# A three-layer-norm decoder layer on one core: maxima, projections and stack transfers laid out anew over an attention step

## The chip, the core and the metric

The kernel runs on one core of a Trainium2 chip. The core has a matrix engine (TensorE, PE), three elementwise engines (VectorE or DVE, ScalarE or ACT, GpSimd or POOL), a queue engine that here only issues transfers (SyncE, SP), and 16 DMA engines. The engines run their own instruction streams and wait for each other by semaphores. The metric is the device time of one execution in microseconds (us). Before the change the median of 3 runs is 845.59 us (845.39 to 846.37).

## The reference

Four sequences of 512 tokens, 512 channels, float32.

```python
def _L0_attn_ref(x, w_qkv, b_qkv, w_o, b_o):      # 16 heads of 32
    qkv = x @ w_qkv + b_qkv                        # then split into q, k, v per head
    q = q * cos + rotate_half(q) * sin             # rotary position tables
    k = k * cos + rotate_half(k) * sin
    logits = jnp.einsum('bhqd,bhkd->bhqk', q, k) / math.sqrt(hd)
    logits = jnp.where(causal, logits, -9e15)
    attn = jnp.einsum('bhqk,bhkd->bhqd', softmax(logits), v)
    return attn @ w_o + b_o

x = _layernorm(x + attention(x))
x = _layernorm(x + gated layer with the matrix ctx[e] of the token's own expert e, 4 experts)
x = _layernorm(x + relu(x @ W_up.T) @ W_down.T + sum(softmax(top 2 gates)) * (x @ W_expert))
```

The change touches the first of the three lines, the attention part, alone.

## The kernel before

**Steps.** The 16 heads stand in 4 groups of 4 heads (GH = 4). A step `s = 4 b + g` handles one group of one of the 4 sequences ("batches" b). The code counts g from 1 to 4 in a hardware loop over b = 0, 1, 2: g = 1, 2, 3 are the groups 1 to 3 of batch b, and g = 4 is group 0 of the next batch. Step 0 stands ahead of the loop, steps 13 to 15 behind it. What comes after the attention, the expert part, starts some 512 us into the span.

**Split precision.** A product that must be exact to float32 is three products: every operand is a high part of reduced precision and a low rest (`three`, lines 441 to 445).

**What a step does.** Each engine's `run_step` walks through 16 units u, one for each (key tile, head). In a unit TensorE makes one block of transposed scores (`score_exp`, line 534), and ScalarE takes its exponential (`exp_scores`, line 779). Behind the exponentials of a key tile GpSimd masks the diagonal blocks of its four heads (`diagonal`, line 922), and TensorE multiplies by v and by ones (`weighted`, line 547), for the sums and the denominators. Around this, a step prepares later ones:

- Maxima of the next step. TensorE makes the scores the other way round (`score_max`, line 512, 12 of them, m = 0 to 11, three per head), VectorE adds the mask and takes the row maximum (`maximum`, line 1051). Two banks of PSUM take turns, so product m waits until maximum m - 2 was read. When all 12 are there, `negate` (1057, 1059) writes the negated maxima, TensorE transposes them (`aux_transposes`, line 522), and ScalarE copies them into the stack as extra rows (`aux_rows`, line 767). Without these rows the next step's first score product can't start.
- q, k and v of the step after the next. TensorE projects q and k in halves (`project`) and v in halves (`project_v`); ScalarE adds the bias (`projected`, line 750), VectorE swaps halves of heads (`swapped`, line 1030), GpSimd multiplies by the two tables (`turned`, line 916, two products each for q and k), VectorE adds (`rotated`, line 1036), ScalarE rounds (`stack_hi`, line 761), and VectorE takes the rest (`rotated_lo`, line 1042). SP then copies high and low parts into the stacks `qstack` and `kstack`, three copies of 32 rows each per head and operand (`stack_rows`, line 372, 24 transfers a step). It may do so once the step that still uses the stack has issued its last product of that head.
- x of the next batch is transposed in g = 1 (`x_transposes`, line 474, then `x_hi`, line 745, and `x_lo`, line 1024). The output projection of the finished batch runs in g = 4 (`out_project`), VectorE adds the residual and takes the statistics (`add_residual`, lines 1087 and 1089, then `moments`, 1098), GpSimd computes the inverse roots (`rows_out`, lines 933 to 937), VectorE scales the rows (`normalize_rows`, line 1103) and GpSimd writes them out by token position (`row_out`, line 927). The residual's bias is added on GpSimd (`residual`, line 958).
- The finished step's sums are divided by their denominators on VectorE in unit 0 (`normalize`, lines 1068 to 1075), rounded on ScalarE in unit 1 (`attn_round`, line 789), the rest taken in unit 2 (`attn_rest`, line 1079).

**What sets the order.** Nothing is planned at run time. In which unit each of these pieces stands is written by hand, in tables and in the `if u in ...` lines of every engine's `run_step`; the engines carry them out in that order. `A_STEPS` lists the uses of the two banks `ringA` in a batch, from which the semaphore counts are worked out.

```python
PROJECT_UNIT = {0: (0, 0), 1: (0, 1), 2: (1, 0), 3: (1, 1), 5: (2, 0), 7: (2, 1)}   # unit: (q k v, half)
MAX_UNIT = (4, 4, 5, 5, 6, 6, 7, 7, 8, 9, 10, 11)                                  # of maximum m
FILL_UNIT = 10                                                                     # x, or output projection
```

In the last batch `matrix_transposes`, `matrix_hi` and `matrix_lo` (lines 566, 785, 1115) prepare the expert matrices in the units, and SP loads these matrices behind its stack transfers (lines 411 to 423).

## Time and profile before

| | |
|---|---|
| median of 3 runs | 845.59 us |
| profiled execution | 845.55 us, of which the span from first to last instruction 843.8 |
| mean granted TensorE clock | 0.953 |
| TensorE busy | 730.4 us (87%) |
| VectorE busy | 524.3 us (62%) |
| ScalarE busy | 306.5 us (36%) |
| GpSimd busy | 223.5 us (26%) |
| VectorE waiting for ScalarE, `swapped` (line 1030) | 41.6 us in 32 waits |
| TensorE's weight loads waiting for VectorE at `score_max` (line 512) | 53.5 us in 72 waits |
| ScalarE waiting for the auxiliary transposes (line 767) | 29.2 us in 16 waits |

Busy time is the time in which an engine carries out an instruction. A wait is put down to the instruction whose semaphore came last. TensorE's products overlap: each is listed with about 0.17 us of latency on top of the time after which the next can start, so work on TensorE is best read from start to start.

### The profile page before, as it was taken

The page shows a single profiled execution, that of the slowest core. Times are in us where ns is not written, and L with a number is a line of the kernel's source. Part 1 is how long each engine was busy: PE and PEld are TensorE (multiplying, and loading weights), DVE is VectorE, ACT ScalarE, POOL GpSimd, SP SyncE. Part 2 cuts the span into 40 slices and gives each one's busy share as a digit, 9 for nine tenths or more (in the row PEclk, how much of TensorE's full clock was granted, in tenths as well). Part 3 has the DMA queues.
Part 4 walks back from the last instruction along what each step waited for, and adds up shares of the span by engine and source line. Part 5 has one row for each costly group of instructions (what it writes and reads, how often), then busy time and mean ns, then how long its engine had stood idle before and what let it go on. Part 6 is the DMA issues. An engine that isn't in the chain of part 4 may idle for free.

```text
span 843.8 us, 14605 instructions
## 1 busy us (share of the span) xinstructions
PE 730.4 (87%) x4404; PEld 562.5 (67%) x4405; DVE 524.3 (62%) x1349; ACT 306.5 (36%) x599; POOL 223.5 (26%) x280
## 2 busy tenths in 40 slices
PE   4768989898888997988997783799999999999994
PEld 3635666566655675666664462588888888888884
DVE  3767855676766657566777553366666666666663
ACT  3324445433544425445246622122222222222221
POOL 0503223334153323352151313011111111121111
PEclk9959999999999999899999996799999999999998
DMA  8349633214142331532144512001001011011010
GB/s 246 102 103 267 165 83 95 58 41 127 47 153 51 74 89 50 162 75 66 37 149 107 218 51 75 12 24 32 29 25 37 25 37 37 25 37 37 25 38 3
DMA packets 44408, 65.73 MB, mean 78 GB/s; under 512 B 14280, under 2 KB 16328, under 8 KB 44369
## 3 DMA queue, kind: packets, MB, share of 16 engines
q1 hardware_dynamic: 39840, 56.87, 24.2%
q0 software_dynamic: 2800, 8.43, 2.7%
q10 hardware_dynamic: 1728, 0.01, 0.1%
q8 instruction: 13, 0.21, 0.1%
q14 instruction: 27, 0.21, 0.1%
HBM read 26.43 MB, written 14.46 MB: 48 GB/s over the span
## 4 chain that ended last, share of the span: by engine, by line
PE 74%; DVE 12%; issue 5%; ACT 4%; DMA 3%; SPq 1%; POOL 1%; DVEq 0%; POOLq 0%; ACTq 0%
PE A L443 11%; PE A L444 10%; PE A L445 10%; PE B L512 6%; PE num L547 5%; PE B L661 4%; PE den L547 4%; PE C L534 3%; DVE B L1051 3%; PE num L443 2%; PE num L445 2%; PE num L444 2%; PE C L445 2%; PE C L443 2%; PE C L444 2%
## 5 line engine op out<-in xcount | busy, mean ns | idle before, releaser
L443 PE MATMUL A<-arena 128*128 128x512 f32 (+2 forms) x472 | 178.9, 379 | 7.2 <-DVE arena L1277 2.9
L444 PE MATMUL A<-arena 128*128 128x512 f32 (+2 forms) x472 | 174.7, 370 | 0.0
L445 PE MATMUL A<-arena 128*128 128x512 f32 (+2 forms) x472 | 173.9, 368 | 0.0
L1051 DVE CUSTOM_DVE_ANT_0 B<-B,cst 128x128 f32<-128x128 f32 (+3 forms) x256 | 120.7, 511 | 20.5 <-PE B L512 20.1
L443 PEld LDWEIGHTS A<-arena 128*128 128x128 f32 x472 | 91.7, 194 | 24.8 <-issue 5.0
L512 PE MATMUL B<-arena 96*128 96x256 f32 (+2 forms) x256 | 76.7, 371 | 33.4 <-DVE mx L1051 32.6
L1277 DVE TENSOR_TENSOR arena<-B,arena 128x512 fp32r<-128x512 f32 x77 | 53.0, 688 | 80.0 <-ACT arena L865 80.0
L445 PEld LDWEIGHTS A<-arena 128*128 128x128 f32 x472 | 91.5, 194 | 15.1
L444 PEld LDWEIGHTS A<-arena 128*128 128x128 f32 x472 | 91.8, 195 | 13.5
L534 PE MATMUL C<-arena 128*128 128x256 f32 (+2 forms) x256 | 88.2, 363 | 5.0 <-ACT probsA L779 3.9
L916 POOL TENSOR_TENSOR rope<-rope,cst 128x512 f32<-128x512 f32 x64 | 81.8, 1307 | 26.2 <-DVE rope L1030 26.2
L779 ACT ACTIVATE probsA<-C 128x512 f32<-128x512 f32 (+1 forms) x128 | 62.2, 492 | 66.9 <-PE C L534 66.2
L779 ACT ACTIVATE probsB<-C 128x384 f32<-128x384 f32 (+1 forms) x128 | 48.3, 385 | 102.2 <-PE C L534 102.0
L512 PEld LDWEIGHTS B<-arena 96*128 96x128 f32 x256 | 44.2, 196 | 55.1 <-DVE mx L1051 53.5
L922 POOL TENSOR_SCALAR_AFFINE_SELECT probsA<-probsA 128x512 f32<-128x512 f32 x32 | 24.5, 764 | 199.3 <-ACT probsA L779 195.0
L534 PEld LDWEIGHTS C<-arena 128*128 128x128 f32 x256 | 48.5, 191 | 36.2 <-issue 21.1
L865 ACT CAST arena<-B 128x512 fp32r<-128x512 f32 x77 | 44.7, 580 | 57.4 <-PE B L661 57.4
L998 POOL TENSOR_SCALAR var<-mv 128x1 f32<-128x1 f32 x38 | 8.5, 224 | 193.2 <-DVE mv L1291 193.2
L443 PE MATMUL C<-arena 128*128 128x260 f32 x152 | 45.9, 302 | 0.0
L922 POOL TENSOR_SCALAR_AFFINE_SELECT probsB<-probsB 128x512 f32<-128x512 f32 x32 | 20.3, 634 | 91.1 <-ACT probsB L779 91.1
L445 PE MATMUL C<-arena 128*128 128x260 f32 x152 | 43.0, 283 | 0.0
L444 PE MATMUL C<-arena 128*128 128x260 f32 x152 | 42.8, 281 | 0.0
(153 smaller groups left out, 1310.8 us busy)
## 6 DMA issues: line engine op xcount, KB each, us to landing
arena<-rope SPq DMA_DIRECT2D x384, 64.0 KB, 2.0
probsB<-sorted_rows SPq DMA_DIRECT2D x20, 256.5 KB, 2.7
sorted_rows<-ybuf SPq DMA_DIRECT2D x20, 256.0 KB, 4.2
x_in<-in_x_dram SPq DMA_DIRECT2D x4, 1024.0 KB, 6.7
rows<-in_x_dram SPq DMA_DIRECT2D x4, 1024.0 KB, 7.1
x_in<-in_ctx_dram SPq DMA_DIRECT2D x2, 1024.0 KB, 7.8
rope<-in_ctx_dram SPq DMA_DIRECT2D x2, 1024.0 KB, 8.8
probsA<-in_L_attn_w_qkv_dram SPq DMA_DIRECT2D x2, 768.0 KB, 8.0
```

What stands on the lines that cost most here:

```text
L443: pe.matmul(o, l_hi, r_hi, start=first, stop=False)
L444: pe.matmul(o, l_hi, r_lo, start=False, stop=False)
L445: return pe.matmul(o, l_lo, r_hi, start=False, stop=last)
L512: mm = pe.matmul(ringB[m % 2][:, i * 2 * P:i * 2 * P + w], qstack[g % 2][0:AUXROW, h, qt * P:(qt + 1) * P], kstack[g % 2][0:AUXROW, h, 0:w ...
L534: pe.matmul(ringC[nC_odd(nC_score, s, g, j)][:, 0:w], kstack[g % 2][:, h, kt * P:(kt + 1) * P], qstack[g % 2][:, h, S - w:S], start=True, ...
L547: mm = pe.matmul(o[h * HD:(h + 1) * HD, kt * P:S], lhs, probs[:, h, 0:w], start=(kt == 0), stop=(kt == TT - 1))
L779: act.activation(probs[:, h, 0:w], ringC[nC_odd(nC_score, s, g, j)][:, off:off + w], ACT.Exp, scale=SCALE).then_inc(c_read, 1)
L865: act.copy(dst, ringB[odd][:].rearrange("p (k t) -> p k t", k=KT)).then_inc(t_hi, 1)
L916: pool.tensor_tensor(a, a, table, ALU.mult).then_inc(rope_mul, 1)
L922: pool.affine_select(out=probs[:, :, 0:P], in_=probs[:, :, 0:P], compare_op=ALU.is_ge, fill=zero, base=0, pattern=[[0, GH], [1, P]], chann ...
L1051: a = dve.tensor_tensor_reduce(scores, scores, mask[:, S - w:S], 1.0, -3.0e38, ALU.add, ALU.max, mx[:, qt, h:h + 1])
L1277: dve.tensor_tensor(lo, ringB[odd][:].rearrange("p (k t) -> p k t", k=KT), hi.bitcast(F32), ALU.subtract).then_inc(t_read, 1)
```

## The change

1. `MAX_UNIT` becomes (1, 2, ..., 12): the 12 maxima stand one in a unit, in units 1 to 12.
2. v's halves move: from units 5 and 7 to unit 11 and behind unit 15 (written as unit J = 16), there behind the auxiliary transposes; in g = 1 to units 6 and 8, in g = 4 to unit 13 and behind unit 15. ScalarE's copy of v stands behind its copy of the auxiliary rows, except in g = 1 (unit 9). `A_STEPS` ends on "oooo" + "v" accordingly.
3. The weighted sum of key tile 2 moves from behind the auxiliary transposes into unit 13. That of tile 3 stays behind the last unit.
4. x's transposes move from units 10 to 13 to 9, 11, 13 and 14; the output projection from units 10 to 13 to 5, 7, 9 and 11, with the residual sums on VectorE one unit later and the moments in unit 13. The roots on GpSimd (`roots`) stand between the masks of tile 2 and 3.
5. The four additions of the residual's bias on GpSimd, all at the end of g = 2, become two in g = 2 and two in g = 3, each time one behind the mask of tile 1 and one behind that of tile 3.
6. Rope: k's swap moves from unit 4 to 5, the rounding from units 6 and 9 to 7 and 11, the second add from 8 to 9, the rests from 7 and 10 to 8 and 12. The second rest so stands between maximum 11 and the negation.
7. The stacks of q and k lie in one tensor, `qkstack`, and a head's six transfers become three of twice the size; a step has 12 instead of 24.

```diff
-        qstack, kstack = zip(*[(carve(GH, S), carve(GH, S)) for _ in range(2)])
+        qkstack = [carve(2, GH, S) for _ in range(2)]
+        qstack, kstack = [[a[:, c] for a in qkstack] for c in range(2)]
...
+        STACKED = 3 * 16
...
-        A_STEPS = "qkv" + "xxxx" + "qkv" + "qkv" + "qkv" + "oooo"
+        A_STEPS = "qkv" + "xxxx" + "qkv" + "qkv" + "qk" + "oooo" + "v"
...
-        PROJECT_UNIT = {0: (0, 0), 1: (0, 1), 2: (1, 0), 3: (1, 1), 5: (2, 0), 7: (2, 1)}
-        MAX_UNIT = (4, 4, 5, 5, 6, 6, 7, 7, 8, 9, 10, 11)
-        FILL_UNIT = 10
+        Q_AND_K = {0: (0, 0), 1: (0, 1), 2: (1, 0), 3: (1, 1)}
+        PROJECT_UNIT = {0: Q_AND_K | {11: (2, 0), J: (2, 1)}, 1: Q_AND_K | {6: (2, 0), 8: (2, 1)},
+                        4: Q_AND_K | {13: (2, 0), J: (2, 1)}}
+        MAX_UNIT = (1, 2, 3, 4, 5, 6, 7, 8, 9, 10, 11, 12)
+        X_UNIT = {9: 0, 11: 1, 13: 2, 14: 3}
+        OUT_UNIT = {5: 0, 7: 1, 9: 2, 11: 3}
...
-                src, q, k = rope[h * HD:(h + 1) * HD, s % 2], qstack[s % 2], kstack[s % 2]
-                for dst, r, c, part in ((k, 0, 1, 1), (q, 0, 0, 1), (k, 1, 1, 0), (q, 1, 0, 1), (k, 2, 1, 1), (q, 2, 0, 0)):
-                    sp.dma_start(dst[r * HD:(r + 1) * HD, h, :].bitcast(F32), src[:, c, part, :]).then_inc(stacked[s % 2][h], 16)
+                src = rope[h * HD:(h + 1) * HD, s % 2].rearrange("p c a s -> p (c a) s")
+                both = qkstack[s % 2]
+                for r, parts in enumerate((slice(1, 4, 2), slice(1, 3), slice(0, 4, 3))):
+                    sp.dma_start(both[r * HD:(r + 1) * HD, :, h, :].bitcast(F32), src[:, parts, :]).then_inc(stacked[s % 2][h], 16)
...
-                    pe.wait_ge(stacked[g % 2][h], 96 * stacked_before(b, g) + 96)
+                    pe.wait_ge(stacked[g % 2][h], STACKED * (stacked_before(b, g) + 1))
...
-                for u in range(J):
-                    if more >= 2 and u in PROJECT_UNIT:
-                        c, half = PROJECT_UNIT[u]
+                for u in range(J + 1):
+                    if u == J and more >= 1:
+                        aux_transposes(s + 1, g + 1)
+                    if more >= 2 and u in PROJECT_UNIT[g]:
+                        c, half = PROJECT_UNIT[g][u]
...
+                    if u == J:
+                        break
...
-                    if FILL_UNIT <= u < FILL_UNIT + TT:
-                        if g == 1 and more >= G:
-                            x_transposes(b + 1, u - FILL_UNIT, (b, at_x(u - FILL_UNIT)))
-                        if g == G:
-                            out_project(b, u - FILL_UNIT)
-                    if u in (5, 9):
+                    if g == 1 and more >= G and u in X_UNIT:
+                        x_transposes(b + 1, X_UNIT[u], (b, at_x(X_UNIT[u])))
+                    if g == G and u in OUT_UNIT:
+                        out_project(b, OUT_UNIT[u])
+                    if u in (5, 9, 13):
                         weighted(s, g, (u - 5) // 4)
-                if more >= 1:
-                    aux_transposes(s + 1, g + 1)
-                weighted(s, g, 2)
...
-                            projected(g + 2, u // 2 - 1, step_qkv(b, g, u // 2 - 1))
-                        if u == 6:
-                            stack_hi(s + 2, g, 0)
-                        if u == 8:
+                            projected(g + 2, u // 4, step_qkv(b, g, u // 4))
+                        if u in (7, 11):
+                            stack_hi(s + 2, g, u // 11)
+                        if g == 1 and u == 9:
                             projected_v(g + 2, step_qkv(b, g, 2))
-                        if u == 9:
-                            stack_hi(s + 2, g, 1)
-                    if g == 1 and more >= G and FILL_UNIT <= u < FILL_UNIT + TT:
-                        x_hi(b + 1, u - FILL_UNIT, (b, at_x(u - FILL_UNIT)))
+                    if g == 1 and more >= G and u in X_UNIT:
+                        x_hi(b + 1, X_UNIT[u], (b, at_x(X_UNIT[u])))
                 if more >= 1:
                     aux_rows(s + 1, g + 1)
+                if more >= 2 and g != 1:
+                    projected_v(g + 2, step_qkv(b, g, 2))
...
-            def rows_out(b):
+            def roots(b):
...
+            def rows_out(b):
...
-            def residual(b):
-                pool.wait_ge(res_loaded, 16 * b + 16)
-                for tt in range(TT):
-                    pool.tensor_tensor(rows[:, tt, 0:D], rows[:, tt, 0:D], bo[:], ALU.add).then_inc(res_ready, 1)
+            def residual(b, tt):
+                if tt == 0:
+                    pool.wait_ge(res_loaded, 16 * b + 16)
+                pool.tensor_tensor(rows[:, tt, 0:D], rows[:, tt, 0:D], bo[:], ALU.add).then_inc(res_ready, 1)
...
+                if g in (2, 3):
+                    residual(b, 2 * g - 4)
                 diagonal(s, 2)
+                if g == G:
+                    roots(b)
                 diagonal(s, 3)
-                if g == 2:
-                    residual(b)
+                if g in (2, 3):
+                    residual(b, 2 * g - 3)
...
-                    if more >= 2 and u in (3, 4):
+                    if more >= 2 and u in (3, 5):
                         n_act = 6 if g == 0 else ACT_LOOP + ACT_BATCH * b + 3 * (g - 1)
-                        swapped(n_act + u - 3, g, u - 3)
+                        swapped(n_act + u // 5, g, u // 5)
...
-                    if FILL_UNIT <= u < FILL_UNIT + TT:
-                        if g == 1 and more >= G:
-                            x_lo(b + 1, u - FILL_UNIT, (b, at_x(u - FILL_UNIT)))
-                        if g == G:
-                            add_residual(b, u - FILL_UNIT)
+                    if g == 1 and more >= G and u in X_UNIT:
+                        x_lo(b + 1, X_UNIT[u], (b, at_x(X_UNIT[u])))
+                    if g == G and u - 1 in OUT_UNIT:
+                        add_residual(b, OUT_UNIT[u - 1])
+                    if g == G and u == 13:
+                        moments(b)
                     if more >= 2:
-                        if u in (5, 8):
-                            rotated(s + 2, g, u // 8)
-                        if u in (7, 10):
-                            rotated_lo(s + 2, g, u // 10)
+                        if u in (5, 9):
+                            rotated(s + 2, g, u // 9)
+                        if u in (8, 12):
+                            rotated_lo(s + 2, g, u // 12)
...
-                    moments(b)
```

**What stands where on TensorE.** The end of a step g = 2 before the change, from its last score product on. `C` are score products, `C<-cst,aux` the auxiliary transposes, `num` and `den` the weighted sums, `A` projections (128x512: q); REGISTER_ALU and ISA rows work out semaphore values:

```order
L534 MATMUL C<-arena 128x256
L518 ISA
L520 ISA
L522 MATMUL C<-cst,aux 128x128 x4
L539 REGISTER_ALU
L547 MATMUL num<-probsA,vv 32x256 x4
L547 MATMUL den<-probsA,ones 32x256 x4
L539 REGISTER_ALU
L547 MATMUL num<-probsB,vv 32x128 x4
L547 MATMUL den<-probsB,ones 32x128 x4
L465 REGISTER_ALU
L443 MATMUL A<-arena 128x512
```

The weighted sums of tile 2 (32x256) and 3 (32x128) follow the auxiliary transposes, then the next step's q. The same place after the change:

```order
L556 MATMUL num<-probsA,vv 32x256 x4
L556 MATMUL den<-probsA,ones 32x256 x4
L541 REGISTER_ALU
L543 MATMUL C<-arena 128x256
L541 REGISTER_ALU
L543 MATMUL C<-arena 128x256
L527 ISA
L529 ISA
L531 MATMUL C<-cst,aux 128x128 x4
L451 MATMUL A<-arena 128x256
...
L556 MATMUL num<-probsB,vv 32x128 x4
```

Tile 2's sums stand ahead of the auxiliary transposes, and twelve products of v's second half (128x256) stand behind them, ahead of tile 3's sums.

**What stands where on VectorE.** The first maxima of a step g = 2 before the change. `rope<-rope` is a swap (SHUFFLE) or an add, `B,mx` a row maximum, `arena<-rden` the rest of the finished attention:

```order
L1079 SCALAR_TENSOR_TENSOR arena<-rden,bqkv,arena 128x512
L331 REGISTER_ALU
L1030 STREAM_SHUFFLE rope<-rope 128x512
L331 REGISTER_ALU
L1030 STREAM_SHUFFLE rope<-rope 128x512
L331 ISA
L1051 ISA B,mx<-B,cst 128x128
L1051 ISA mx 128x1
L1051 ISA B,mx<-B,cst 128x256
L1051 ISA mx 128x1
...
L1036 TENSOR_TENSOR rope<-rope 128x512
```

After the change:

```order
L1067 ISA B,mx<-B,cst 128x128
L1067 ISA mx 128x1
L1067 ISA B,mx<-B,cst 128x256
L1067 ISA mx 128x1
L1095 SCALAR_TENSOR_TENSOR arena<-rden,bqkv,arena 128x512
L334 REGISTER_ALU
L1067 ISA B,mx<-B,cst 128x384
L1067 ISA mx 128x1
L334 REGISTER_ALU
L1046 STREAM_SHUFFLE rope<-rope 128x512
L334 REGISTER_ALU
L1067 ISA B,mx<-B,cst 128x512
...
L1052 TENSOR_TENSOR rope<-rope 128x512
```

Maximum 0 now stands ahead of the finished attention's rest, maximum 1 behind it, maximum 2 behind the first swap. Before, all stood behind both swaps.

## Rows read from the trace of the kernel before

**Rows 1.** Busy time per stretch; each stretch one step, exp0 to exp0.
```profile
core 0: us, PE busy (x) PEld busy (x) DVE busy (x) ACT busy (x) POOL busy (x), PEclk, DMA share, GB/s
199.20:227.90 28.70, 22.85 (x165) 16.18 (x164) 21.42 (x58) 13.81 (x27) 11.85 (x12) 1.00 0.29 84
227.90:253.80 25.90, 22.84 (x149) 15.72 (x149) 17.11 (x49) 12.06 (x23) 12.94 (x12) 0.93 0.48 145
253.80:278.10 24.30, 21.23 (x149) 14.71 (x148) 15.45 (x47) 12.05 (x23) 8.00 (x8) 1.00 0.24 58
278.10:311.50 33.40, 31.44 (x198) 23.51 (x197) 20.90 (x59) 12.05 (x23) 8.91 (x11) 1.00 0.25 61
311.50:342.90 31.40, 25.75 (x165) 17.89 (x164) 21.90 (x59) 13.81 (x27) 11.53 (x12) 0.89 0.29 83
424.90:448.60 23.70, 20.54 (x148) 13.85 (x146) 18.14 (x52) 11.86 (x23) 12.32 (x12) 1.00 0.42 133
```

**Rows 2.** Timeline of TensorE, a plain step (s = 7).
```profile
start us, us, engine line op out<-in xcount [idle before <-releaser]
253.81 0.40 PE L534 MATMUL C<-arena 128*128 128x512 f32 x1
255.43 0.39 PE L534 MATMUL C<-arena 128*128 128x512 f32 x1
...
262.19 1.02 PE L512 MATMUL B<-arena 96*128 96x512 f32 x3 [1.02 <-DVE mx L1051]
...
265.27 0.58 PE L512 MATMUL B<-arena 96*128 96x384 f32 x2
267.11 0.34 PE L534 MATMUL C<-arena 128*128 128x384 f32 x1
...
274.60 0.66 PE L522 MATMUL C<-cst,aux 128*128 128x128 f32 x4 [1.27 <-DVE aux L1059]
...
278.12 0.39 PE L534 MATMUL C<-arena 128*128 128x512 f32 x1
```

**Rows 3.** Timeline of VectorE, the same step.
```profile
263.50 0.33 DVE L1051 CUSTOM_DVE_ANT_0 B<-B,cst 128x128 f32<-128x128 f32 x1
...
264.13 1.79 DVE L1036 TENSOR_TENSOR rope<-rope 128x512 f32<-128x512 f32 x1
265.84 0.55 DVE L1051 CUSTOM_DVE_ANT_0 B<-B,cst 128x384 f32<-128x384 f32 x1
...
270.20 0.69 DVE L1036 TENSOR_TENSOR rope<-rope 128x512 f32<-128x512 f32 x1
...
272.28 0.69 DVE L1042 TENSOR_TENSOR rope<-rope 128x512 fp32r<-128x512 f32 x1
272.89 0.69 DVE L1051 CUSTOM_DVE_ANT_0 B<-B,cst 128x512 f32<-128x512 f32 x1
```

**Rows 4.** Timeline of GpSimd, the same step.
```profile
259.79 0.64 POOL L922 TENSOR_SCALAR_AFFINE_SELECT probsA<-probsA 128x512 f32<-128x512 f32 x1 [6.29 <-ACT probsA L779]
260.39 4.98 POOL L916 TENSOR_TENSOR rope<-rope,cst 128x512 f32<-128x512 f32 x4
```

**Rows 5.** Timeline of ScalarE, the same step's end.
```profile
275.29 1.86 ACT L767 CAST arena<-C 32x2048 fp32r<-32x2048 f32 x1 [1.65 <-PE C L522]
```

**Rows 6.** Timeline of four engines where g = 1 (s = 5) begins.
```profile
197.69 1.05 POOL L937 TENSOR_TENSOR rstd<-var,halves 128x4 f32<-128x4 f32 x1
...
202.20 0.72 DVE L1068 STREAM_TRANSPOSE rden<-den 128x512 f32<-128x512 f32 x1 [1.50 <-issue]
...
204.71 0.72 ACT L789 ACTIVATE arena<-rden,bqkv 128x512 fp32r<-128x512 f32 x1 [2.90 <-DVE rden L1075]
...
205.96 0.44 PE L534 MATMUL C<-arena 128*128 128x384 f32 x1 [1.62 <-ACT probsA L779]
```

**Rows 7.** Timeline of TensorE, the end of that step.
```profile
222.92 0.66 PE L474 MATMUL A<-cst,x_in 128*128 128x128 f32 x4 [1.34 <-DVE arena L1024]
```

**Rows 8.** Timelines of SyncE and TensorE, s = 14 to 15.
```profile
444.44 15.81 SPq L372 DMA_DIRECT2D arena<-rope  x24
...
472.25 0.63 PE L566 MATMUL A<-cst,x_in 128*128 128x128 f32 x4 [2.04 <-DMA x_in<-in_ctx_dram]
```

**Rows 9.** DMA issues: KB each, median us to landing.
```profile
arena<-rope SPq DMA_DIRECT2D x384, 64.0 KB, 2.0
```

11 lines of the change are left out of this document (6 added, 5 removed).

## Prediction, made before the changed kernel ran

> **What bounds the kernel now.** I read the table of the page first, then the time and the engines' busy share per step, then one plain step engine by engine, then the waits. The attention part is 16 steps. A step is counted here from its first score product on TensorE ("exp0") to the next step's. With both clocks equal they last: the first group of a batch (g = 1) 28.7 us, a plain one (g = 2, 3) 24.3, the one with the output projection (g = 4) 33.4, and the last batch's first group 23.7 [rows 1]. One plain step shows 25.9, and its granted clock is 0.93, where its neighbour has 1.00 and 24.3: a stretch at the lower clock level (1.2 GHz) costs about 1.6. The first group of the batch behind shows 31.4 at 0.89, so 2.7 more than its like [rows 1].
>
> TensorE is busiest, but it is not what sets a plain step. Its waits are for VectorE: 1.02 us before the second pair of maxima, and 1.27 before the auxiliary transposes, because the last maximum and the negation come late [rows 2]. The auxiliary transposes start 20.8 us after exp0 (253.81 to 274.60), and the next exp0 follows 3.52 us later [rows 2]. So the step is: time until the maxima are negated, plus a fixed tail. The expert part behind 512 us isn't touched.
>
> **Building blocks.** Unit 0 to unit 1 takes 1.62 us, half a projection of q or k (1.39) and a score product (0.23) [rows 2]. Half of v's projection is 1.84 less two maxima's products of together about 0.4, so 1.44 [rows 2]. The tail of 3.52 is 0.59 for the transposes, about 1.5 for the weighted sums of tiles 2 and 3 (twice as many columns in tile 2, so 1.0 and 0.5) and 1.4 for the next q half [rows 2]. On VectorE a maximum costs 0.63 us from start to start, a rope operation that is not held up 0.61, and from the last maximum's start to the transposes it is 1.7, so 1.1 for the negation and its way to TensorE [rows 2, 3].
>
> **Plain steps (s = 0, 2, 3, 6, 7, 10, 11).** Maxima 0 to 2 move from units 4 and 5 into units 1 to 3, in which VectorE had little to do. But only maximum 4 changes sides of the first rotated add: four stand before it today, five then. That is the catch, for this add waits for the product on GpSimd, whose chain begins with the mask after exp3 (5.98 us after exp0) and then four products of 1.25 each [rows 4]. Units 1 to 3 now hold three maxima's products, so exp3 comes 0.4 later, and q's two table products end at 9.5. The add then meets the next GpSimd product. Today the first add took 1.79 us, the second 0.69, and it ended 0.6 behind that product [rows 3, 4]. I place its end at 11.3 (today 12.0: 265.84 less 253.81 [rows 2, 3]). Seven maxima are left behind it, today eight. Seven by 0.63, three rope operations by 0.61 and 1.1 for the negation give 18.6; I add 1.3 for waits: 0.4 behind the second weighted sum, 1.0 behind v's half in unit 11, which is 1.44 on TensorE ahead of maximum 10. Transposes: 19.9. Today 20.8.
> Now the tail. Tile 2's weighted sum (1.0) leaves it, half of v (1.44) enters: 3.52 - 1.0 + 1.44 = 3.95. Next exp0 at 23.8; with the transposes at 0.45 instead of 0.59, since nothing is queued behind their results, 23.6. ScalarE's copy of the auxiliary rows takes 1.86 [rows 5] and is over 2.5 us behind the transposes' start, and v's copy follows inside the q half, so neither is on the path. Gain 0.7 each, 4.9 together. The bounds: 0 (the waits grow by 0.7) and 1.4 (the added waits fall away).
>
> **Steps with the output projection (s = 4, 8, 12).** The four projections (2.7 us each) move from units 10 to 13 to units 5, 7, 9, 11, between the maxima. There TensorE has 17 us of work against 16 on VectorE (nine maxima, rope, four residual sums with statistics), so the waits in the middle (today 3 us, the 1.02 above among them) nearly go. But behind the last maximum VectorE has 1.35 of the last residual sum (an estimate: two operations of the 0.69 kind), 0.6 of rope and 1.1 of negation, and the last maximum itself 0.6: 3.7 against 2.5 on TensorE (half of v 1.44, tile 2's 1.0): a wait of 1.2. Then the roots: GpSimd now computes them ahead of the last mask, and the power alone is 1.05 [rows 6]. Moments, variance and power end about 1.9 behind the negation, the mask 0.64 later [rows 4], so the last weighted sum starts 0.75 late. The middle gives back 2.6 of its 3, the tail behind the transposes grows by 0.3 and the mask's 0.75, and the transposes' wait is no shorter: 31.9 against 33.4. Gain 1.5 each, 4.5 together; bounds 0.3 and 3.
>
> **First groups (s = 1, 5, 9).** Two things. First, today the normalization of rows holds VectorE until the next step has begun: the transpose of the denominators starts only at 202.20, ScalarE waits 2.90 us for it in front of its next exponential, and TensorE 1.62 for that [rows 6]. With the moments in unit 13 and the roots ahead of the last mask, the rows are scaled about 1.5 us into the next step and the reciprocals ready at its 1.6 us, before ScalarE asks for them (2.6). That returns 1.8 us in s = 5 and 9. Second, x's transposes run in units 9, 11, 13, 14 instead of 10 to 13, and the 1.34 us wait of the fourth for its bank [rows 7] is covered; both v halves are in units 6 and 8, where TensorE waited. By the same walk as above the transposes of the auxiliary rows come at 20.5, the last x half is subtracted at 21.7, and the next exp0 at 23.4. Against 28.7 (26.9 without the 1.8): 5.3, 5.3 and 3.5, together 14. Bounds 8 and 16.
>
> **Last batch (s = 13, 14, 15).** s = 13 is a first group without x: 23.7 to 21.3, gain 2.4. In s = 14 no rope stands between the maxima, and all of them can follow the matrix work: transposes 3 us earlier. Then s = 15 waits 2.04 us for a matrix, since SP first issues 24 stack transfers in 15.81 us [rows 8]. Twelve merged ones of the same 0.63 each take 7.6, so the matrix lands 7.6 earlier: the wait goes. Less what ScalarE's copy then still asks: 4.3. s = 15 gains 0.2.
>
> **The merged transfers elsewhere** are worth nothing. They move the same bytes. Head 0 is now wanted in unit 1, at 1.8 us behind exp0 instead of 5.2. The last rotated half is ready at 19.0 of the step before (4.6 ahead of exp0), three issues of 0.63 and a landing of 2.0 [rows 9] bring it 0.7 before exp0, 2.5 ahead of its use. If issue and landing both double, it is 1.4 late in each plain step: that is a bound of +14 for 10 steps, and I take the nearer row, the single issue of 0.63.
>
> **Sum.** 4.9 + 4.5 + 14 + 2.4 + 4.3 + 0.2 = 30.3. The profiled execution took 845.55 (span 843.8), the median of the runs is 845.59, so the two can be used alike. 845.6 - 30.3 = **815**.
>
> **Rivals.**
> *GpSimd paces it.* Maxima that are early only wait longer for the rotated add, and the end of the chain doesn't move: for it speaks the idle time before the add (it starts with the GpSimd product and ends with it [rows 3, 4]), against it that VectorE also had two idle waits behind it. Plain steps 0, g = 4 0.3 each, the rest at its lower bound (8 + 1.2 + 3.5): 13.6, so 832.
> *The mask port.* Two of the four residual adds now follow the second mask of g = 2 and 3, beside the second rotated add; today they stand behind the last mask. If that add blocks as the first does, 1.1 us (1.79 less 0.69 [rows 3]) in 6 steps, 6.6: 822. The Trainium skill says so too ("SBUF — State Buffer", Who interferes with whom): a VectorE instruction with two SBUF inputs and a GpSimd one that reads SBUF exclude each other for a whole instruction. By that rule the trace agrees: the add of 0.69 took 1.79 beside a product, the maxima beside the same products kept their time.
> *The clock.* The stretches at the lower level (1.6 us in s = 6, 2.7 in s = 9 [rows 1]) follow sparse step ends. If a denser end keeps the clock up, these 4.3 come on top, and at most as much again where I read no row: 807 to 811. I keep them in the forecast, since the middle of the step gets a sparse stretch of its own (units 6 to 8).
> *Slower.* The negation now stands behind the second rotated rest (0.6), half of v and the roots behind the transposes. If the transposes come no earlier than 20.8, then each plain step pays 0.4 of tail and 0.6 of VectorE: 7; g = 4 0.75, 0.6, 0.44 and the 1.4 of residual sum, 10 in all; g = 1 0.6 each. With late heads in unit 1 on top (14, above) and the sure gains of 1.8 twice and 4.3: +25 net, 870; without the heads 856. It decides from transposes later than 20.4 us behind exp0.
>
> **Chances.** Forecast 0.52, GpSimd 0.18, port 0.12, clock 0.10, slower 0.06, no change 0.02. The range for eight in ten is 806 to 833: it takes in the clock's 807 and GpSimd's 832; the forecast's own range is 809 to 824. A measurement of this kernel can tell about 0.2% from no change (1.7 us). Faster 0.92, same 0.02, slower 0.06.
>
> **What would show it.** Steps of 23.6, 31.9 and 23.4 us from exp0 to exp0; auxiliary transposes 19.9 behind exp0; no wait of TensorE for ScalarE in unit 4 of s = 5 and 9, none for a matrix at s = 15; 192 stack transfers at 0.63. The prediction is wrong if the first rotated add ends behind 12 us, if the second one takes over 1 us in g = 2 and 3, if TensorE waits for a head's stack in unit 1, or if v's half delays maximum 10 by more than 1 us.

## The result, and the profile after

| | before | after |
|---|---|---|
| median | 845.98 us (845.39 to 846.71, 4 runs) | 817.52 us (816.08 to 819.81, 4 runs) |
| ratio | | 0.9674, 95% interval [0.9657, 0.9690] |
| span of the profiled execution | 843.8 us | 816.2 us |
| mean granted TensorE clock | 0.953 | 0.957 |
| TensorE, VectorE, ScalarE, GpSimd busy | 730, 524, 307, 224 us | 724, 528, 302, 227 us |

The change saves 28.5 us of the median, 27.6 of the profiled span; 30.3 were forecast. (The median before stands on one run more than the one given above.) No engine has less work worth speaking of: what went is waiting.

The steps again from exp0 to exp0, for the changed kernel; the columns and the order (g = 1, a plain step at the lower clock, a plain step, g = 4, g = 1, the last batch's first group) are those of [rows 1]:

```profile
190.40:214.40 24.00, 22.38 (x166) 16.16 (x165) 19.45 (x54) 13.67 (x27) 11.41 (x12) 1.00 0.38 103
214.40:239.80 25.40, 22.95 (x150) 14.87 (x148) 17.06 (x48) 11.64 (x23) 10.40 (x10) 0.93 0.53 150
239.80:263.60 23.80, 21.34 (x149) 14.62 (x148) 16.98 (x48) 11.63 (x23) 10.42 (x10) 1.00 0.29 66
263.60:295.90 32.30, 31.45 (x197) 23.34 (x196) 22.64 (x62) 11.72 (x23) 10.33 (x12) 1.00 0.22 50
295.90:320.30 24.40, 22.42 (x166) 16.14 (x165) 19.45 (x54) 13.67 (x27) 11.06 (x12) 1.00 0.38 102
401.70:423.30 21.60, 20.05 (x147) 13.63 (x145) 16.52 (x49) 11.50 (x24) 11.04 (x12) 1.00 0.54 153
```

A plain step is 23.8 where it was 24.3, g = 4 is 32.3 where it was 33.4, g = 1 is 24.0 where it was 28.7. The second row shows that the clock still falls for a stretch (0.93) and costs 1.6 there. One plain step (s = 7) of the changed kernel, TensorE's timeline, to be laid beside [rows 2]:

```profile
239.80 0.39 PE L543 MATMUL C<-arena 128*128 128x512 f32 x1
...
251.84 0.44 PE L521 MATMUL B<-arena 96*128 96x384 f32 x1 [1.57 <-DVE mx L1067]
...
257.79 0.64 PE L556 MATMUL num<-probsA,vv 128*32 128x256 f32 x8 [0.42 <-POOL probsA L931]
...
259.54 0.66 PE L531 MATMUL C<-cst,aux 128*128 128x128 f32 x4 [0.25 <-ACT probsB L788]
259.95 0.36 PE L451 MATMUL A<-arena 128*128 128x256 f32 x1
...
261.56 0.42 PE L556 MATMUL num<-probsB,vv 128*32 128x128 f32 x8
...
262.13 0.50 PE L451 MATMUL A<-arena 128*128 128x512 f32 x1
...
263.62 0.39 PE L543 MATMUL C<-arena 128*128 128x512 f32 x1
```

VectorE in the same step, which answers to [rows 3], and under it GpSimd, which answers to [rows 4]:

```profile
249.37 1.75 DVE L1052 TENSOR_TENSOR rope<-rope 128x512 f32<-128x512 f32 x1 [0.92 <-POOL rope L925]
...
252.96 1.68 DVE L1058 TENSOR_TENSOR rope<-rope 128x512 fp32r<-128x512 f32 x1
...
255.17 0.68 DVE L1052 TENSOR_TENSOR rope<-rope 128x512 f32<-128x512 f32 x1
...
256.87 0.57 DVE L1067 CUSTOM_DVE_ANT_0 B<-B,cst 128x384 f32<-128x384 f32 x1 [0.37 <-PE B L521]
...
258.00 0.69 DVE L1058 TENSOR_TENSOR rope<-rope 128x512 fp32r<-128x512 f32 x1
...
258.81 0.17 DVE L1075 SCALAR_TENSOR_TENSOR aux<-mx,aux 128x16 fp32r<-128x16 f32 x1
...
246.81 5.44 POOL L925 TENSOR_TENSOR rope<-rope,cst 128x512 f32<-128x512 f32 x4
...
252.81 1.28 POOL L970 TENSOR_TENSOR rows<-rows,bo 128x512 f32<-128x512 f32 x1
```

The auxiliary transposes start 19.74 us after exp0 (20.8 before), the tail behind them is 4.08 (3.52 before). The transposes no longer wait for VectorE, whose negation is done at 258.98 (258.81 + 0.17), but for ScalarE's last exponential. TensorE's long wait now stands in the middle, in unit 8: 1.57 us before the product of maximum 7, for maximum 5, which VectorE takes behind the first rotated add.

Where g = 1 begins (s = 5), GpSimd, VectorE, ScalarE and TensorE, against [rows 6]:

```profile
186.52 1.05 POOL L946 TENSOR_TENSOR rstd<-var,halves 128x4 f32<-128x4 f32 x1
187.56 0.63 POOL L931 TENSOR_SCALAR_AFFINE_SELECT probsB<-probsB 128x512 f32<-128x512 f32 x1
...
187.61 2.23 DVE L1119 TENSOR_SCALAR rows<-rows,mv,rstd 128x512 f32<-128x512 f32 x4 [1.55 <-POOL rstd L946]
191.30 0.72 DVE L1084 STREAM_TRANSPOSE rden<-den 128x512 f32<-128x512 f32 x1 [1.46 <-issue]
...
193.82 0.72 ACT L798 ACTIVATE arena<-rden,bqkv 128x512 fp32r<-128x512 f32 x1 [0.81 <-DVE rden L1091]
...
188.24 0.42 PE L556 MATMUL num<-probsB,vv 128*32 128x128 f32 x8 [0.43 <-POOL probsB L931]
```

The rows are scaled 0.6 us before the step begins (187.61 + 2.23 against 190.40), and ScalarE waits 0.81 where it waited 2.90. The price stands in the last row: TensorE waits 0.43 for the mask behind the roots.

SyncE, TensorE and the DMA issues for [rows 8, 9]:

```profile
420.36 7.66 SPq L380 DMA_DIRECT2D arena<-rope  x12
...
443.09 0.66 PE L575 MATMUL A<-cst,x_in 128*128 128x128 f32 x4
...
arena<-rope SPq DMA_DIRECT2D x192, 128.0 KB, 2.4
```

12 issues take 7.66 us, 0.64 each, as the small ones did, and TensorE's matrix product at s = 15 has no wait.

**Where the 27.6 us come from.** The sums run over step lengths, read from the starts of exp0 in the two traces:

| steps | forecast | measured |
|---|---|---|
| s = 0, 2, 3, 6, 7, 10, 11 | 4.9 | 3.5 |
| g = 4 (s = 4, 8, 12) | 4.5 | 3.3 |
| s = 1, 5, 9 | 14 | 15.3 |
| s = 13 | 2.4 | 2.1 |
| s = 14 | 4.3 | 3.2 |
| s = 15, and the span outside the steps | 0.2 | 0.3 |

In s = 9, 2.7 us of the 7.1 are clock that came back, and s = 10 pays 1.6 that it did not pay before. The last row is two things that nearly cancel: s = 0 begins 1.1 us earlier, and what follows the start of s = 15 takes 0.8 longer.

### The profile page after: what moved, and what is told of

Same layout as the page of the kernel before. It is cut to its first block, busy times and chain, and to the rows that moved or that the text cites. A ratio compares the mean times of both kernels' runs of the same rounds, so it can differ in the third digit from the quotient of the medians.

```text
span 816.2 us, 14413 instructions
## 1 busy us (share of the span) xinstructions
PE 724.2 (89%) x4404; PEld 556.7 (68%) x4405; DVE 527.7 (65%) x1349; ACT 301.9 (37%) x599; POOL 226.9 (28%) x280
## 4 chain that ended last, share of the span: by engine, by line
PE 77%; DVE 10%; issue 5%; ACT 2%; POOL 2%; DMA 2%; DVEq 0%; POOLq 0%; SPq 0%; ACTq 0%
PE A L451 11%; PE A L452 11%; PE A L453 11%; PE num L556 5%; PE B L521 5%; PE B L670 4%; PE den L556 4%; PE C L543 4%; DVE B L1067 2%; PE num L451 2%; PE num L453 2%; PE num L452 2%; PE C L453 2%; PE C L451 2%; PE C L452 2%
## 5 line engine op out<-in xcount | busy, mean ns | idle before, releaser
L521 PE MATMUL B<-arena 96*128 96x256 f32 (+2 forms) x256 | 80.3, 360 | 24.0 <-DVE mx L1067 21.8
L925 POOL TENSOR_TENSOR rope<-rope,cst 128x512 f32<-128x512 f32 x64 | 88.4, 1412 | 25.0 <-DVE rope L1046 25.0
L543 PE MATMUL C<-arena 128*128 128x256 f32 (+2 forms) x256 | 90.5, 362 | 2.0 <-ACT arena L776 0.9
L931 POOL TENSOR_SCALAR_AFFINE_SELECT probsA<-probsA 128x512 f32<-128x512 f32 x32 | 20.4, 637 | 203.3 <-ACT probsA L788 200.3
L521 PEld LDWEIGHTS B<-arena 96*128 96x128 f32 x256 | 48.2, 197 | 40.7 <-DVE mx L1067 36.9
L788 ACT ACTIVATE probsB<-C 128x384 f32<-128x384 f32 (+1 forms) x128 | 46.2, 386 | 74.3 <-PE C L543 74.2
L1052 DVE TENSOR_TENSOR rope<-rope 128x512 f32<-128x512 f32 x32 | 37.7, 1182 | 11.8 <-POOL rope L925 11.8
```

The lines of the kernel that those rows point to most:

```text
L521: mm = pe.matmul(ringB[m % 2][:, i * 2 * P:i * 2 * P + w], qstack[g % 2][0:AUXROW, h, qt * P:(qt + 1) * P], kstack[g % 2][0:AUXROW, h, 0:w ...
L543: pe.matmul(ringC[nC_odd(nC_score, s, g, j)][:, 0:w], kstack[g % 2][:, h, kt * P:(kt + 1) * P], qstack[g % 2][:, h, S - w:S], start=True, ...
L788: act.activation(probs[:, h, 0:w], ringC[nC_odd(nC_score, s, g, j)][:, off:off + w], ACT.Exp, scale=SCALE).then_inc(c_read, 1)
L925: pool.tensor_tensor(a, a, table, ALU.mult).then_inc(rope_mul, 1)
L1052: dve.tensor_tensor(a, a, rope[:, g % 2, c, 1, :], ALU.add).then_inc(rope_sum, 1)
```

## The experiments

Every ratio is against the kernel before, run on the same chip beside it. "Transposes" is the start of the auxiliary transposes behind exp0, "tail" the time from there to the next exp0; both are differences of two starts. "Clean" is a step whose granted clock is 1.00. Each trace is of one execution, and in which steps the clock falls differs between traces, so steps are compared clean with clean.

### 1. Only the merged transfers

The kernel before, with part 7 of the change alone.

```diff
-                for dst, r, c, part in ((k, 0, 1, 1), ...):
-                    sp.dma_start(dst[r * HD:(r + 1) * HD, h, :]...)
+                for r, parts in enumerate((slice(1, 4, 2), slice(1, 3), slice(0, 4, 3))):
+                    sp.dma_start(both[r * HD:(r + 1) * HD, :, h, :]...)
```

> The kernel before with the merged stack transfers alone. Theory 'layout' (the gain of 28 us comes from where TensorE's waits stood; the merged transfers only take away the wait for a matrix at s = 15): 2.0 us less than before, ratio about 0.9976, 192 stack transfers at 0.63 us each, all steps up to s = 14 unchanged. Rival 'queue' (a large part of the gain comes from the halved number of transfers): 10 us less or more, ratio below 0.988.

Measured: 841.39 us (840.46 to 843.60), ratio 0.9956 [0.9943, 0.9970]. That is 4.1 us less, where 2.0 were expected; even the near end of the interval is 2.5. s = 14 went from 24.06 to 22.15, its matrix wait is gone, and the clean steps kept their lengths (s = 5 alone lost 0.24). So the one wait is 1.9 of the 4.1. The largest of the rest in this trace is s = 9, 2.4 us shorter, as its stretch of low clock is gone. That of s = 6 is gone too, but s = 7 and 11 have one that they did not have. Whether the merge does anything to the clock is not shown.

### 2. Only the table of maxima

```diff
-        MAX_UNIT = (4, 4, 5, 5, 6, 6, 7, 7, 8, 9, 10, 11)
+        MAX_UNIT = (1, 2, 3, 4, 5, 6, 7, 8, 9, 10, 11, 12)
```

> The kernel before with maxima in units 1 to 12 alone; v, x, output projection, rope and transfers stay. Theory 'layout': the auxiliary transposes come 0.5 to 1 us earlier in a plain step and more in s = 14, the tail behind them stays 3.5: 8 to 13 us less, ratio 0.985 to 0.991. Rival 'GpSimd paces': the first rotated add holds the maxima as before and nothing moves: ratio above 0.997.

Measured: 837.47 us (833.32 to 843.18), ratio 0.9900 [0.9865, 0.9935]. In a plain step the transposes came at 19.68, 1.1 earlier, yet the step did not get shorter. Busy time and clock of s = 7, TensorE's transposes at its end, and TensorE's wait at the start of s = 1:

```profile
254.80:279.60 24.80, 22.41 (x150) 15.29 (x149) 16.29 (x47) 11.77 (x23) 7.98 (x8) 0.93 0.22 55
...
274.50 0.82 PE L522 MATMUL C<-cst,aux 128*128 128x128 f32 x4 [1.48 <-DVE aux L1059]
...
90.15 0.51 PE L512 MATMUL B<-arena 96*128 96x256 f32 x2 [2.63 <-DMA arena<-rope]
```

The first row has 0.93 where [rows 1] has 1.00: the tail was 5.09 instead of 3.52, at the lower clock level, and the trace has such a stretch in every step of s = 1 to 11 but s = 4 and 8. In s = 3, 7 and 11 it begins with the transposes, for which TensorE had waited 1.48 us (second row). The gain of the maxima is real, and in this trace the clock takes it back. It is the trace of the slowest of the six runs (843.18 us, clock 0.933); the quickest took 833.32 at 0.945, so in the median 8.0 us are left, the near end of what was expected. The third row is the head that the prediction feared in unit 1. It happens in s = 1 alone, where the stack transfers start late.

### 3. The changed kernel with 24 transfers, and the same with the residual additions at their old place

```diff
-                for r, parts in enumerate((slice(1, 4, 2), slice(1, 3), slice(0, 4, 3))):
-                    sp.dma_start(both[r * HD:(r + 1) * HD, :, h, :]...)
+                for r, parts in enumerate(((1, 3), (1, 2), (0, 3))):
+                    for i, part in enumerate(parts):
+                        sp.dma_start(both[r * HD:(r + 1) * HD, i, h, :]...)
```

> The changed kernel with 24 stack transfers a step again instead of 12, the rest as changed. Theory 'layout': only the wait for a matrix at s = 15 returns, 2 us: ratio to before 0.970. Rival 'late heads': with maximum 0 in unit 1 a head's stack lands late (head 3's last transfer is issued 15 us after the first), TensorE waits for it in each step, 1 us or more in each of 13 steps: ratio 0.98 or more.

Measured: 833.81 us (832.30 to 834.91), ratio 0.9859 [0.9841, 0.9877]: 16 us slower than the changed kernel, when experiment 1 had priced the same transfers at 4. The ratio is the one that the rival gave, but late heads are 3.2 us in this trace (TensorE's waits for `arena<-rope` in s = 1, 9 and 14), and most of the loss stands elsewhere. Plain steps s = 6 and 10 took 29.2 and 29.4. SyncE and GpSimd in s = 6:

```profile
214.95 15.07 SPq L381 DMA_DIRECT2D arena<-rope  x24
230.07 0.62 SPq L415 DMA_DIRECT2D x_in<-in_x_dram  x1
230.73 0.51 SPq L420 DMA_DIRECT2D rows<-in_x_dram  x1
...
238.75 1.26 POOL L971 TENSOR_TENSOR rows<-rows,bo 128x512 f32<-128x512 f32 x1 [6.64 <-DMA rows<-in_x_dram]
239.97 1.09 POOL L932 TENSOR_SCALAR_AFFINE_SELECT probsA<-probsA 128x512 f32<-128x512 f32 x1
```

24 issues of 0.63 put the load of the residual rows at 230.73. It lands 8 us later. The addition that now stands behind the mask of tile 1 waits 6.64 for it, and the mask of tile 2 stands behind the addition, the weighted sum of tile 2 behind that mask. s = 14 has the same chain, and took 26.4 us instead of 20.9. With 12 issues, 7.5 us sooner done, the changed kernel's trace has no wait of GpSimd for these rows.

The second kernel moves the four additions back to the end of g = 2:

```diff
                 if g in (2, 3):
-                    residual(b, 2 * g - 4)
...
-                if g in (2, 3):
-                    residual(b, 2 * g - 3)
+                if g == 2:
+                    for tt in range(TT):
+                        residual(b, tt)
```

> The changed kernel with 24 stack transfers a step and with the four residual additions behind the last mask of g = 2, as before. Theory 'rows behind the stacks' (the 24 transfers cost 16 us in the changed kernel because the load of the residual rows stands behind them on SyncE, the first residual addition waits for it on GpSimd ahead of the third mask, and the weighted sum in unit 13 waits for that mask, 5 us in each of s = 6, 10 and 14): the waits go, about 820 us, ratio 0.969 to 0.972. Rival 'late heads': a stack that lands late costs it, and it stays near 0.986.

Measured: 829.80 us (827.32 to 831.90), ratio 0.9803 [0.9779, 0.9827]. The forecast of 820 was missed. The waits for the rows went (s = 6 and 10 back to 25.4 each, 3.8 and 4.0 less, s = 14 1.3 less), but only 4 us of the median came back. In the trace other steps got longer, s = 1 by 3.2, though it has the same code in both. So the chain is worth 4 us by the medians and 9 by its own steps, and not the whole 16. What else the 24 transfers cost is in TensorE's rows of s = 1 and of the start of s = 15:

```profile
92.34 0.50 PE L522 MATMUL B<-arena 96*128 96x256 f32 x2 [2.98 <-DMA arena<-rope]
...
457.12 1.09 PE L576 MATMUL A<-cst,x_in 128*128 128x128 f32 x4 [3.98 <-DMA x_in<-in_ctx_dram]
```

Head 0 of s = 1 is late (late heads are 5.2 us in all here, the others in s = 2, 9 and 14), the matrix at s = 15 is late by 4.0, and eight steps hold a stretch of low clock, where the changed kernel has two and one that reaches into s = 0.

### 4. Moments and roots behind the step again

```diff
                 diagonal(s, 2)
-                if g == G:
-                    roots(b)
                 diagonal(s, 3)
...
                 if g == G:
+                    roots(b)
                     rows_out(b)
```

and `moments(b)` from VectorE's unit 13 to ahead of `normalize_rows(b)`.

> The changed kernel with moments and roots behind the step, as before. Theory 'layout': s = 5 and 9 lose the 1.8 us each that the early normalization gave, s = 13 0.3, and the three output projection steps get 0.75 back each, since the last mask no longer stands behind the roots: 1.7 us more than the changed kernel, ratio 0.9695. Rival: the last mask behind the roots costs nothing: 3.9 more, ratio 0.972. Rival: the early normalization gave nothing, and the mask's 0.75 is a loss: 2.2 less, ratio 0.965.

Measured: 819.22 us (817.95 to 819.78), ratio 0.9687 [0.9671, 0.9704]. g = 4 ended 0.55 sooner, the next step became 1.4 longer in s = 5 and 1.2 in s = 9: 0.9 us over the five steps. The medians are 1.7 apart, as expected, but their intervals overlap, so it is the steps that show it.

### 5. The weighted sum of tile 2 behind the transposes again

```diff
-                    if u in (5, 9, 13):
+                    if u in (5, 9):
                         weighted(s, g, (u - 5) // 4)
...
+                weighted(s, g, 2)
                 weighted(s, g, 3)
```

> The changed kernel with tile 2's weighted sum behind the auxiliary transposes again. Theory: its 1.0 us returns to the tail, while the transposes come 0.5 earlier (they no longer wait for the last exponentials behind it but for the negation): plain steps 24.3, 0.5 more in 13 steps, 823 to 825 us, ratio 0.974. Rival: the transposes don't come earlier, 1.0 in each: 830, ratio 0.981. Rival: it makes no difference, since v's half covers ScalarE's copy in any case: 0.967.

Measured: 828.43 us (825.99 to 830.26), ratio 0.9804 [0.9785, 0.9822], slower than expected. Two plain steps of it, one clean and one not:

```profile
110.10:134.70 24.60, 21.26 (x150) 14.74 (x148) 17.32 (x48) 11.63 (x23) 10.38 (x10) 1.00 0.45 118
134.70:160.90 26.20, 22.84 (x150) 15.75 (x148) 17.46 (x48) 11.63 (x23) 10.39 (x10) 0.93 0.29 67
```

Clean, the step is 24.65: the transposes start at 19.7 as in the changed kernel, so the sums had not been in their way, and the tail is 0.88 longer. The g = 4 steps are 0.3 to 0.4 longer, and the g = 1 steps 0.5 to 0.9 shorter, so there tile 2's sums stood better behind the transposes. The rest is clock: four of the seven plain steps (s = 3, 6, 10, 11) and s = 13 hold such a stretch, where the changed kernel has two.

### 6. Both halves of v in the middle

v's halves from unit 11 and behind unit 15 into the stretch in which TensorE waits for the first rotated add, in s = 0 and g = 2, 3. ScalarE's copy of v moves along.

```diff
-        PROJECT_UNIT = {0: Q_AND_K | {11: (2, 0), J: (2, 1)}, 1: Q_AND_K | {6: (2, 0), 8: (2, 1)}, ...
+        PROJECT_UNIT = {g: Q_AND_K | {6: (2, 0), 8: (2, 1)} for g in (0, 2, 3)}
```

Once units 5 and 7, as in the kernel before:

> The changed kernel with v's halves in units 5 and 7 again in s = 0 and in g = 2 and 3. Theory 'v costs tail': half of v behind the transposes is 1.44 us of tail that nothing needs, and the other half delays maximum 10; in units 5 and 7 they stand where TensorE waits for VectorE anyway: plain steps of 22.2 us against 23.8, 11 us less in 7 steps, ratio 0.954. Rival 'clock': with the end of the step sparse again TensorE falls to the lower clock level there in nearly every plain step, 1.6 us each, as it does where only the maxima were moved: the gain is eaten, ratio 0.965 to 0.970.

Measured: 806.28 us (805.65 to 807.54), ratio 0.9532 [0.9516, 0.9548]; clean plain steps 22.5.

And units 6 and 8, as the change has them in g = 1:

> The changed kernel with v's halves in units 6 and 8 in s = 0 and in g = 2 and 3, as g = 1 has them. Theory 'v costs tail': as in units 5 and 7, plain steps near 22.2 us, ratio 0.954; unit 8 is where TensorE now waits 1.57 us for the maximum behind the rotated add, so it should be no worse than units 5 and 7. Rival 'clock': lower clock level in the sparse ends, 0.965 to 0.970.

Measured: 803.92 us (802.96 to 804.57), ratio 0.9503 [0.9487, 0.9519]. A plain step (s = 7), by busy time, TensorE's waits at its end, and from its middle a residual addition on GpSimd with VectorE's first rest beside it:

```profile
232.70:254.90 22.20, 20.95 (x150) 14.53 (x149) 16.36 (x48) 11.57 (x23) 10.47 (x10) 1.00 0.31 71
...
249.56 0.50 PE L520 MATMUL B<-arena 96*128 96x512 f32 x1 [0.54 <-DVE mx L1066]
251.97 0.65 PE L530 MATMUL C<-cst,aux 128*128 128x128 f32 x4 [0.36 <-ACT probsB L787]
252.82 0.43 PE L555 MATMUL num<-probsB,vv 128*32 128x128 f32 x8 [0.20 <-POOL probsB L930]
...
245.79 1.30 POOL L969 TENSOR_TENSOR rows<-rows,bo 128x512 f32<-128x512 f32 x1
...
246.74 0.91 DVE L1057 TENSOR_TENSOR rope<-rope 128x512 fp32r<-128x512 f32 x1
```

1.68 us less in each clean plain step: the tail lost 1.16 (4.08 to 2.92) and the transposes came 0.5 sooner (19.23). The 1.57 us wait in the middle is filled with v's work. No stretch of low clock is left between 62 and 454 us of this trace. So the half of v behind the transposes was tail (1.16 of its 1.61), and by the transposes' start the one in unit 11 cost the other 0.5; the two were not moved one at a time.

### 7. The hold of the first rest

Both residual additions of g = 2 and 3 behind the last mask, on the changed kernel:

```diff
-                if g in (2, 3):
-                    residual(b, 2 * g - 4)
                 diagonal(s, 2)
...
                 diagonal(s, 3)
                 if g in (2, 3):
+                    residual(b, 2 * g - 4)
                     residual(b, 2 * g - 3)
```

> The changed kernel, with both residual additions of g = 2 and 3 on GpSimd moved behind the last mask, so that none runs beside the second rotated add or the first rest. In the changed kernel's plain step the first rest takes 1.68 us beside such an addition, where it takes 0.69 otherwise, and v's half stands on TensorE in unit 11 right behind. Theory (the hold is covered: TensorE in unit 11 has 1.44 us of v's half ahead of maximum 10, so the late rest delays nothing that ends the step): the rest goes back to 0.7 us, but the step stays within 0.1 us, and the time within 1 us of the changed kernel's 817.5 (ratio 0.966 to 0.968). Rival (the port costs what the prediction priced): 1.0 us in each of 6 steps, 811 to 812 (0.960).

Measured: 819.28 us (817.33 to 820.65), ratio 0.9685 [0.9668, 0.9701]: not told apart from the changed kernel. VectorE's first rest in its s = 7, and a clean plain step of it:

```profile
254.74 0.69 DVE L1057 TENSOR_TENSOR rope<-rope 128x512 fp32r<-128x512 f32 x1
...
348.50:372.30 23.80, 21.36 (x149) 14.61 (x149) 16.09 (x48) 11.62 (x23) 10.39 (x10) 1.00 0.29 67
```

The rest is back at 0.69, and the step has not moved. The same edit on the version of experiment 6, where v's half no longer stands on TensorE behind the rest:

> v's halves in units 6 and 8 of all groups but g = 4 (803.9 us, ratio 0.9503), and with both residual additions of g = 2 and 3 behind the last mask. There nothing of TensorE's stands between the delayed rest and the maxima: a maximum 10 or 11 has a wait of 0.54 us on TensorE in the plain step, behind a first rest of 0.91 beside an addition of 1.30. Theory (the hold now costs a part): 0.2 to 0.5 us in each of 6 steps, 801 to 803 (0.947 to 0.949). Rival (covered here too): 803.9 +- 0.7 (0.950). Rival (the two additions at the end delay the next step's first product on GpSimd): slower, 805 to 807.

Measured: 803.76 us (802.08 to 804.42), ratio 0.9503 [0.9490, 0.9517], against 803.92. Clean plain steps are 0.17 shorter (21.98 against 22.15), just below the 0.2 that was expected, and in the median it can't be seen.

### 8. The roots alone

The version of experiment 6 with the roots behind the last mask (the diff of experiment 4); the moments stay in unit 13.

> v's halves in units 6 and 8, and the roots of g = 4 on GpSimd behind the last mask again, not between the masks of tile 2 and 3; the moments stay in unit 13. In this arrangement the last weighted sum waits 0.44 us for that mask. Theory (only the moments ahead are needed for the next step's start, the roots ahead of the mask cost the end of g = 4): g = 4 gives back 0.4 to 0.6 us each, the start of g = 1 loses at most 0.2, together 1 to 2 us less: 802 to 803 (0.948 to 0.949). Rival (the roots are what the scaling waits for, so the next step pays): g = 1 0.6 longer, nothing gained, 803.9 (0.950).

Measured: 809.22 us (806.51 to 809.74), ratio 0.9567 [0.9551, 0.9583]. The theory fell. Its rival was right in that the next step pays, and its price was too small. g = 4 gave back 0.53 each. Where the next step begins, on GpSimd, VectorE and ScalarE, and that step (s = 5) by busy time:

```profile
183.96 1.05 POOL L945 TENSOR_TENSOR rstd<-var,halves 128x4 f32<-128x4 f32 x1
...
185.05 1.91 DVE L1117 TENSOR_SCALAR rows<-rows,mv,rstd 128x512 f32<-128x512 f32 x4 [2.08 <-POOL rstd L945]
...
191.39 0.73 ACT L797 ACTIVATE arena<-rden,bqkv 128x512 fp32r<-128x512 f32 x1 [2.02 <-DVE rden L1089]
...
186.70:213.60 26.90, 24.22 (x165) 16.46 (x164) 19.62 (x55) 13.59 (x27) 12.26 (x12) 0.94 0.36 96
```

ScalarE waits 2.02 for the divided sums, with its next exponentials behind them, where the changed kernel shows 0.81: the scaling starts after the roots, and the division comes behind it. That makes units 3 and 4 of s = 5 longer by 1.1, and 1.8 of low clock follow in the middle of the same step. Experiment 4 had shown 1.4 for moments and roots together, so nearly all of it hangs on the roots' place.

Both edits together:

> v's halves in units 6 and 8, both residual additions behind the last mask, and the roots behind the last mask. If the two edits act on different steps (g = 2, 3 the one, g = 4 and 1 the other), their gains add: 799 to 802 (0.945 to 0.948). If the clock decides instead, a short stretch at the lower level comes in at a step's end and takes 1.6 us each: 804 or more.

Measured: 806.03 us (805.70 to 807.25), ratio 0.9541 [0.9528, 0.9554]: 2.1 us slower than the version of experiment 6, where 799 to 802 had been expected. s = 5 and 9 lost 1.1 and 1.3 against experiment 7's second kernel, g = 4 gave back 0.55 each. Here the clock did not fall there, so this is the price of the roots without it.

The quickest versions are the two at 803.8 and 803.9, 1.7% under the changed kernel, and not told apart.

## Why the prediction was right, point by point

815 was forecast and 817.5 measured. The places of the waits were right in the main, but nearly every term was too large, and part of the match is luck. The forecast left the clock out. Some 4 of the 27.6 us are clock that came back (worked out below under the rivals); clean step against clean step the gain is 23.4: 3.3 in the plain steps, 3.3 in g = 4, 11.6 in the first groups, 5.2 in the last batch, where 4.9, 4.5, 14 and 6.7 had been put down.

- **Plain steps.** The first rotated add ended at 11.3, on the spot (249.37 + 1.75 less 239.80). The transposes were set at 19.9 and came at 19.74. But what sets them was named wrongly. The forecast counted maxima and negation on VectorE; the negation was done 0.56 us before the transposes started. In VectorE's own count the 1.0 us booked behind v's half was 0.37 (its wait before maximum 10), and the first rest, held by GpSimd, took 1.0 more than its 0.61. The two misses cancel, so that 19.9 came out near is in part chance. (The two waits of 0.4 and 1.0 were also added as 1.3.) The end hangs on v's half in unit 11, which delays the exponentials of units 11 to 15, on the mask of tile 2 (0.42) and on ScalarE (0.25). Experiment 6 shows it: without v's half there, they start 0.5 sooner. The tail was put at 3.95, corrected to some 3.7 and measured at 4.08: v's half took 1.61 from start to start instead of 1.44, tile 3's sums 0.57 instead of 0.5, and the q half 1.49 instead of 1.4. The correction for quicker transposes was right (0.41 instead of 0.59). Gain per clean step 0.4 to 0.5, not 0.7.
- **g = 4.** The structure held: the tail grew by 1.13 (1.05 forecast, from 0.3 and 0.75). The middle gave back 2.2, not 2.6. 1.1 each instead of 1.5.
- **First groups.** Transposes forecast at 20.5, found at 20.28 in s = 5. The step is 24.0, not 23.4, as the tail grew from 3.52 to 3.73 and was taken for 2.9. The rows were scaled 0.6 us before the step, not 1.5 into it. The early scaling returned less than the sum had: experiments 4 and 8 price it at 1.1 to 1.4 in s = 5 and 9, less 0.55 in g = 4 for the roots. Forecast was 1.8 less 0.75.
- **Last batch.** s = 14 is the term most in error: "transposes 3 us earlier" were 1.2 (19.56 to 18.33). TensorE's waits ahead of them, all but one for VectorE (matrix rests and maxima), fell only from 4.4 to 3.2 us. The matrix wait went as priced: the tail lost 1.92, against a wait of 2.04. (Twelve issues fewer bring the matrix forward by 15.81 less 7.6, so 8.2 us, where the sum had 7.6.)
- **Merged transfers, "worth nothing elsewhere".** This step was wrong. The sum asked only whether 12 issues were early enough, and they were; it did not ask what 24 would have done in the new order. Experiment 3 puts that at 16 us. 4 to 9 of them are a chain of a load on SyncE's queue, a residual addition, the mask of tile 2 and its weighted sum, so the merge is what makes the moved residual additions free. The others are late heads, the late matrix and more stretches of low clock. For the total it made no difference, because the change contains both.
- **The rivals.** "GpSimd paces it" is refuted: the transposes did come 1.0 earlier in the plain step. The port's price was looked for at the wrong instruction, the second rotated add, which kept 0.68. The first rest met the residual addition instead and took 1.68 (0.69 before). The rest grew by 1.0 us. The Trainium skill ("SBUF — State Buffer", Who interferes with whom) calls the port pair that the two engines share an exclusive lock; by that rule the trace agrees, with 1.68 us against 0.69. Experiment 7 shows that it cost nothing, as TensorE had v's half to do: with that half elsewhere the hold was 0.22 (0.91 against 0.69), and taking it away gave 0.17 a step. The clock rival was half right. Before, five steps (s = 0, 1, 2, 6, 9) paid 1.0 to 2.7 us at their ends, 8.5 together. Now s = 6 and 10 pay 1.6 each in the middle, where the forecast had pointed, and s = 0 pays 1.4, by a stretch that reaches into its start. So some 4 of the 28 us are clock. The slower rival's point of decision, transposes later than 20.4 in plain steps, wasn't reached in a clean step.

What stays open: why a stretch of low clock follows the wait in the middle of s = 6 and 10 and not in s = 2, 3, 7 and 11, whose rows read alike. It is no property of the step: the trace of experiment 7's first kernel has the stretch in s = 6, 7 and 10, that of experiment 4 in s = 6 and 11. With v's halves in this wait, four of five traces have none in s = 1 to 14; the fifth, with the roots alone moved (experiment 8), has one in s = 5, 9 and 14. What decides in the single step was not found.

## What to carry to other kernels

Find the wait of the bounding engine that ends each step. Ahead of it work is free wherever that engine waits anyway; behind it work is step length: a projection's half put there cost 1.2 us a step here (13.6 in all, with its other half and the clock). When a wait for a load can now stand ahead of a mask, follow the queue of that load: a merge of transfers that is worth 4 us alone was worth 16 in the new order. And add up a gain step by step at one clock level, for here the clock gave back 4 us that hid how much the sum was too large.

## What the runs showed of the hardware

- **A wait in the middle can cost twice.** TensorE waits 1.57 us in unit 8 of each plain step; in two of seven the granted clock fell to its lower level (1.2 GHz) right behind it. The wait in s = 6, and the same eight products (`den<-probsB,ones`) in two plain steps of the changed kernel, s = 6 and s = 7:

```profile
226.44 0.44 PE L521 MATMUL B<-arena 96*128 96x384 f32 x1 [1.57 <-DVE mx L1067]
...
229.03 1.50 PE L556 MATMUL den<-probsB,ones 128*32 128x384 f32 x8
...
253.57 0.83 PE L556 MATMUL den<-probsB,ones 128*32 128x384 f32 x8
```

  The stretch adds 1.6 us to s = 6. With the same wait filled, the trace of experiment 6 has none in the whole attention part behind the first step. With maxima moved alone (experiment 2, the slowest run), six of seven plain steps have one of their own, which eats the 1.1 us they gain.
- **An issue's price doesn't go by its size.** SyncE spends 0.66 us on each 64 KB transfer [rows 8] and 0.64 on each of 128 KB; the landing goes from 2.0 to 2.4 us [rows 9].
- **GpSimd's hold reached a second kind of VectorE instruction.** The rest took 0.69 us alone, 1.68 where it began beside a residual addition of 1.28, and 0.91 where it began 1.0 after the start of one of 1.30 (experiment 6), while the maxima, which read PSUM, kept their time beside GpSimd's products (0.57 us for 384 columns with and without one). The kernel before had it already, in a place that the prediction did not look at: the second rest of s = 1, 5 and 9 took 0.98 there, beside a mask.
